# A split weight buffer in the Wo projection and a reordered quantization queue in the last stage of a transformer layer

**Profile.** One profiled execution on the slowest core, in us unless ns is written; L12 is line 12 of the kernel. 1 busy time (PEld: TensorE's weight loads), 2 busy tenths in 40 slices (PEclk: granted clock), 3 DMA queues, 4 the chain that ended last, 5 costly groups with the idle time before them and its releaser, 6 DMA issues.

```text
span 3535.5 us, 39682 instructions; the slowest of 8 cores (3511.7 to 3535.5 us)
## 1 busy us (share of the span) xinstructions
PE 2350.3 (66%) x12638; PEld 1172.8 (33%) x12872; DVE 2068.6 (59%) x2799; ACT 1577.1 (45%) x1925; POOL 1222.1 (35%) x904
## 2 busy tenths in 40 slices
PE   2987666564416888888878887888888864444460
PEld 1333444321103333333334443333333332222230
DVE  5001666314378777777777777777777764444425
ACT  5012555201336666666645555666666642223201
POOL 0221000000035555555555555555555533322210
PEclk9997666787657999999989988999999986666685
DMA  5641000132123333333223333333333311121114
GB/s 159 68 49 22 1 1 1 24 48 60 60 36 56 51 47 49 47 47 48 49 53 72 72 73 60 48 48 48 48 48 48 48 36 36 37 41 36 36 42 178
DMA packets 95086, 179.62 MB, mean 51 GB/s; under 512 B 9760, under 2 KB 34976, under 8 KB 90272
## 3 DMA queue, kind: packets, MB, share of 16 engines
q0 software_dynamic: 81984, 121.67, 23.3%
q1 hardware_dynamic: 5984, 30.21, 2.6%
q10 hardware_dynamic: 6912, 25.17, 1.8%
HBM read 273.48 MB, written 25.17 MB: 84 GB/s over the span
## 4 chain that ended last, share of the span: by engine, by line
PE 39%; DVE 16%; issue 16%; ACT 11%; POOL 9%; DMA 7%; ACTq 0%; DVEq 0%; POOLq 0%; SPq 0%
PE pps L935 14%; PE pjp L1026 8%; POOL RD L825 7%; DVE RD L819 4%; ACT RB L849 4%; PE wop L506 3%; POOL RB L825 2%; PE kvps L361 2%; PE aps L471 2%; PE qps L330 2%; DVE RB L811 2%; DMA RB<-wo 2%; DVE RB L819 2%; PE trc L840 2%; DMA ppart<-RG 2%
## 5 line engine op out<-in xcount | busy, mean ns | idle before, releaser
L935 PE MATMUL pps<-RC,RB 128*128 128x512 bf16 x3976 | 965.5, 402 | 11.0 <-issue 4.0
L825 POOL TENSOR_TENSOR RD<-RD 128x1024 bf16<-128x1024 bf16 x216 | 476.5, 2223 | 363.5 <-DVE RD L819 363.5
L935 PEld LDWEIGHTS pps<-RC,RB 128*128 128x128 bf16 x4096 | 419.5, 103 | 531.9 <-issue 109.9
L1026 PE MATMUL pjp<-RA,RB 128*128 128x512 bf16 x1989 | 482.7, 404 | 8.1 <-issue 3.8
L825 POOL TENSOR_TENSOR RB<-RB 128x1024 bf16<-128x1024 bf16 x168 | 467.1, 2797 | 18.4 <-DVE RB L819 17.1
L849 ACT ACTIVATE RB<-trc 128x1024 bf16<-128x1024 bf16 x272 | 278.2, 1023 | 207.9 <-PE trc L840 189.7
L766 POOL DMA_DIRECT2D RB<-wgu x128 | 71.7, 560 | 780.6 <-ACT RB L788 533.9
L777 DVE TENSOR_REDUCE qrow<-RD 128x16 f32<-128x1024 bf16 x216 | 256.9, 1214 | 139.7 <-DMA RD<-wp 95.6
L849 ACT ACTIVATE RB<-trd 128x1024 bf16<-128x1024 bf16 x112 | 114.6, 1023 | 481.4 <-PE trd L840 326.2
L1026 PEld LDWEIGHTS pjp<-RA,RB 128*128 128x128 bf16 x2048 | 211.4, 104 | 270.1 <-issue 61.7
L840 PE MATMUL trd<-idn_sb,RD 128*128 128x128 bf16 x640 | 78.2, 298 | 320.9 <-POOL RD L825 266.5
(11 more groups left out here) (140 smaller groups left out, 2818.1 us busy)
## 6 DMA issues: line engine op xcount, KB each, us to landing
RB<-wgu POOLq DMA_DIRECT2D x128, 256.0 KB, 4.3
RD<-wgu POOLq DMA_DIRECT2D x128, 256.0 KB, 6.9
RD<-wp POOLq DMA_DIRECT2D x88, 256.0 KB, 4.9
RB<-wp POOLq DMA_DIRECT2D x40, 256.0 KB, 4.3
RA<-x SPq DMA_DIRECT2D x8, 1024.0 KB, 12.8
RF<-wq POOLq DMA_DIRECT2D x64, 128.0 KB, 3.9
RB<-wo POOLq DMA_DIRECT2D x4, 2048.0 KB, 16.1
x2buf<-RA ACTq DMA_DIRECT2D x8, 1024.0 KB, 3.9
```

Source lines behind the costliest of these rows:

```text
L825: p.op("gpsimd", lambda eng, a=sc["qa"], m=sc["qms"], g=sc["qsg"]: eng.tensor_tensor(out=a, in0=m, in1=g, op=ALU.mult), reads=[("qms", k_) ...
L935: p.op("tensor", lambda eng, ps=ps, c=c, m=m, hcl=hcl, wv=wv: eng.matmul(ps[:, m * 512:(m + 1) * 512], lhsT=wv[:, c, hcl * 128:(hcl + 1) * ...
L1026: p.op("tensor", lambda eng, ps=ps, ci=ci, m=m, rb=rb: eng.matmul(ps[:, m * 512:(m + 1) * 512], lhsT=wsl[rb][:, ci * 128:(ci + 1) * 128], ...
```

**Timings so far.**

| what | value |
|---|---|
| median of 3 runs | 3537.74 us |
| profiled execution's own time | 3537.17 us |
| span of the profiled core (core 2) | 3535.5 us |
| TensorE matmuls busy | 2350.3 us, 66% |
| VectorE busy | 2068.6 us, 59% |
| ScalarE busy | 1577.1 us, 45% |
| GpSimd busy | 1222.1 us, 35% |
| chain that ended last | PE 39%, DVE 16%, issue 16%, ACT 11%, POOL 9%, DMA 7% |

**Reference program.**

```python
x = x + _layernorm(attn(_layernorm(x), Wq, Wk, Wv) @ Wo)
def ternary_quant(w_fp32, g=64):
    w = w_fp32.astype(jnp.bfloat16)
    w_g = w.reshape(-1, g)
    scale = jnp.clip(jnp.mean(jnp.abs(w_g), axis=-1, keepdims=True), 1e-08, None)
    q = jnp.clip(jnp.round(w_g / scale), -1, 1)
    w_hat = (q * scale).reshape(w.shape)
    return w + jax.lax.stop_gradient(w_hat - w)
gate, up = split(x @ ternary_quant(w_gate_up).T)      # 2 x 8192 x 2048 weights
hn = rms_norm(silu(gate) * up)
x = x + _layernorm(hn @ ternary_quant(w_proj).T)      # 2048 x 8192 weights
```

**Modification.** The scratch of attention (`pf`, `pb`, `pts`) moves to other regions, and the Wo buffer becomes two halves of eight row blocks each. Slice 0 is loaded at the start of attention, and each later slice after the matmuls of the slice before. In the last down stage a unit's steps are load (`a1`), Abs and Sign (`a2`), group sums to product (`b1`), and transposes with copy (`b2`); a fixed list orders them, with the load of a unit ahead of the transposes of the one before. A pass makes seven calls of `rstep` in place of six, one of them ahead of its matmuls. `emit_qA_g` is split into the functions below, and for the other slices the small scale operations on VectorE keep their order among VectorE's.

```diff
-        pf = [RBf[:, 8192 + i * WIN: 8192 + (i + 1) * WIN] for i in range(3)]
-        pb = [RB[:, 20224 + i * WIN: 20224 + (i + 1) * WIN] for i in range(3)]
-        pts = [RB[:, 22144 + i * WIN: 22144 + (i + 1) * WIN] for i in range(3)]
+        pf = [RFf[:, i * WIN:(i + 1) * WIN] for i in range(2)]
+        pb = [RF[:, 2560 + i * WIN: 2560 + (i + 1) * WIN] for i in range(2)]
+        pts = [REb[:, 6144 + i * WIN: 6144 + (i + 1) * WIN] for i in range(2)]
...
+        whalf = [RB[:, 16384:20480], RB[:, 20480:24576]]
+        wo_r = wo_d.rearrange("(c p) f -> p c f", p=128)
+
+        def wo_load(dsl, hf):
+            src = wo_r[:, hf * 8:(hf + 1) * 8, dsl * 512:(dsl + 1) * 512]
+            p.op("gpsimd", lambda eng, src=src, hf=hf: eng.dma_start(
+                out=whalf[hf].rearrange("p (c f) -> p c f", f=512), in_=src),
+                writes=[("wor", dsl, hf)] + ([("wor", dsl - 1, hf)] if dsl > 0 else []),
+                dma=True)
+
+        wo_load(0, 0)
+        wo_load(0, 1)
...
         for dsl in range(4):
-            src = wo_d.rearrange("(c p) f -> p c f", p=128)[:, :, dsl * 512:(dsl + 1) * 512]
-            p.op("gpsimd", lambda eng, src=src: eng.dma_start(out=woring, in_=src),
-                 writes=[("woring",)], dma=True)
...
-                        rhs=woring[:, c * 512:(c + 1) * 512],
+                        rhs=whalf[c // 8][:, (c % 8) * 512:(c % 8 + 1) * 512],
                         start=(c == 0), stop=(c == DC - 1)),
-                        reads=[("woring",)] + ([("wopf", me)] if c == 0 else []),
+                        reads=[("wor", dsl, c // 8)] + ([("wopf", me)] if c == 0 else []),
...
+            if dsl + 1 < 4:
+                wo_load(dsl + 1, 0)
+                wo_load(dsl + 1, 1)
...
         RSETS = [2, 3]
-        rst = {"a": 0, "b1": 0, "b2": 0}
+        NU = (NSLICE - RLIM) * 2
+        rseq = [("a1", 0), ("a2", 0), ("b1", 0), ("a1", 1)]
+        for u_ in range(1, NU):
+            rseq += [("b2", u_ - 1), ("a2", u_), ("b1", u_)]
+            if u_ + 1 < NU:
+                rseq += [("a1", u_ + 1)]
+        rseq += [("b2", NU - 1)]
+        rsi = [0]
+        rdone = {"b2": 0}
...
         def rstep():
-            if rst["b2"] < rst["b1"]:
-                jobs, sid = runit_jobs(rst["b2"])
+            if rsi[0] >= len(rseq):
+                return
+            stg, u = rseq[rsi[0]]
+            rsi[0] += 1
+            jobs, sid = runit_jobs(u)
+            if stg == "a1":
+                emit_qdma_g(jobs, RSETS)
+            elif stg == "a2":
+                emit_qA2_g(jobs, RSETS)
+            elif stg == "b1":
+                emit_qRED_g(jobs, RSETS)
+                emit_qTS_g(jobs, RSETS)
+                emit_qB1_g(jobs, RSETS)
+            else:
                 emit_qB2_g(jobs, RSETS, sid)
-                rst["b2"] += 1
-            elif rst["b1"] < rst["a"]:
-                jobs, sid = runit_jobs(rst["b1"])
-                emit_qB1_g(jobs, RSETS)
-                rst["b1"] += 1
-            elif rst["a"] < (NSLICE - RLIM) * 2:
-                jobs, sid = runit_jobs(rst["a"])
-                emit_qdma_g(jobs, RSETS)
-                emit_qA_g(jobs, RSETS)
-                rst["a"] += 1
+                rdone["b2"] += 1
...
                 pump_half_a()
+                if hhalf == 1:
+                    rstep()
                 rb = sid % RING
...
                 pump_half_b1()
                 if hhalf == 1:
+                    rstep()
                     rstep()
...
                 if hhalf == 1:
                     rstep()
                     rstep()
-                    rstep()
                 pump_half_b()
```

More of the change, by code:

```diff
@@ L491, in ano @@
             return RE[:, (t - 6) * D:(t - 5) * D]
-        woring = RB[:, 16384:16384 + DC * 512]
         sc_wo = ExitStack()
@@ L771, in emit_qdma, with emit_qRED_g @@
             qdma_done.add(sid)
-        def emit_qA_g(jobs, sets):
-            n = len(jobs)
-            for i in range(n):
+        def emit_qRED_g(jobs, sets):
+            for i in range(len(jobs)):
                 k_ = sets[i]
@@ L780, in emit_qA_g, with emit_qTS_g, emit_qA1_g, emit_qA2_g @@
                     reads=[("wnat", k_)], writes=[("qr", k_)])
+        def emit_qTS_g(jobs, sets):
+            for i in range(len(jobs)):
+                k_ = sets[i]
+                p.op("vector", lambda eng, a=qsc[k_]["qr"], b=qsc[k_]["qs"]: eng.tensor_scalar(
+                    out=b, in0=a, scalar1=1.0 / 64, scalar2=1e-8, op0=ALU.mult, op1=ALU.max),
+                    reads=[("qr", k_)], writes=[("qs", k_)])
+                p.op("vector", lambda eng, a=qsc[k_]["qs"], b=qsc[k_]["qt"]: eng.tensor_scalar_mul(
+                    out=b, in0=a, scalar1=THR),
+                    reads=[("qs", k_)], writes=[("qt", k_)])
+        def emit_qA1_g(jobs, sets):
+            emit_qRED_g(jobs, sets)
+            emit_qTS_g(jobs, sets)
+        def emit_qA2_g(jobs, sets):
+            n = len(jobs)
             for i in range(n):
@@ L790, in emit_qA_g @@
                     reads=[("wnat", k_)], writes=[("qsg", k_)])
[L791 to L798, removed]
         def emit_qA(sid):
-            emit_qA_g(qjobs[sid * 4:(sid + 1) * 4], SETS4)
+            jobs = qjobs[sid * 4:(sid + 1) * 4]
+            emit_qA1_g(jobs, SETS4)
+            emit_qA2_g(jobs, SETS4)
         def emit_qB1_g(jobs, sets):
@@ L1018, in build @@
                 else:
-                    assert rst["b2"] >= (sid - RLIM + 1) * 2, ("tail unit", sid)
+                    assert rdone["b2"] >= (sid - RLIM + 1) * 2, ("tail unit", sid)
                 pump_half_a()
+                if hhalf == 1:
+                    rstep()
                 rb = sid % RING
```

**Estimate beforehand.** The prediction took the last down stage to be bound by a serial quantization chain, latency rather than throughput, and the Wo projection by load waits. 3538 - 29 - 150 = 3359 us, 8 times in 10 between 3325 and 3400.

**Outcome.** Change in run time: -5.4%.

The changed kernel takes 3360.9 us, the median of 10 runs. Its time against the kernel before is 0.9455 (95% interval 0.9406 to 0.9505), so it is about 5.5% faster. Of the 10 runs of either kernel some are disturbed (the cores of one die take some per cent longer at a lower clock), so the kernel before has a median of 3568.63 us in this comparison; the ratio leaves those runs out, and without them the changed kernel has a median of 3358 us. The two profiled executions differ by 180.5 us: the span fell from 3535.5 us (core 2) to 3355.0 us (core 4).

What follows compares the result with a forecast made beforehand.

Steps and rivals of the forecast that it cites:

- 29 less from the Wo projection: Wo projection: TensorE's four idle waits for Wo loads shrink, 17 us at the first and 12 at the later ones.
- 150 less from the last down stage: Last down stage: fourteen passes in 394 us plus two bare ones make 427 us, against 577 before.
- The sum of the stage: Last down stage: four successive passes take about 20, 30, 30 and 35 us instead of 43 each, about 29 a pass.
- shifted steps: Last down stage: seven steps, 1.75 units, a pass shift their place, so some units quantize under the 16 us of matmuls.
- The step that failed: Last down stage: loading weights a unit ahead takes the 4 us load off the serial chain.
- My terms for a unit: Last down stage, a unit's serial chain: load 4.0 us, Abs to product 6.9, product to transposes and matmuls 6.4.
- 17 us for the first load: Wo projection: the first Wo load lands during attention, so its wait of about 17 us goes.
- 4 for each later one: Wo projection, later loads: half 0 starts about 2 us early, its eight matmuls run during half 1; 12 us together.
- The forecast's other case: Last down stage: TensorE meets unfinished units at each transpose; only 26 us less here, about 3483 in all; within 2%: 0.04.

**Why the prediction was right.**

I forecast 3359 us, 29 less from the Wo projection and 150 less from the last down stage. The measured median is 3360.9 us, the ratio 0.9455 (0.9406 to 0.9505).

**The main cause.** In the last down stage one pass computes 128 of the outputs, and the weights of 12 slices are quantized in 24 units. The units share one scratch, so they form a serial chain of 16 to 17 us each. In the kernel before, one unit of each pass ran after the matmuls had ended, ahead of the next, and the other had its comparisons on VectorE behind the addition that needs the results of the pass's matmuls. No unit was finished under the matmuls, and 24 units took 511.5 us, 21.3 each. The change calls the quantization twice between the matmuls and that addition where it called it once, and its list and seventh call shift the steps from pass to pass. Then units are quantized while the matmuls run, and 24 units take 399.0 us, 16.6 each.

Each part was run by itself. The stage, from its first matmul to the start of its last, as the median of the eight cores (us), with the lowest and highest core:

| kernel | stage | cores |
|---|---|---|
| before | 575.3 | 575.0 to 576.3 |
| before, with the one call moved ahead of the addition | 457.0 | 455.9 to 463.1 |
| changed, with that call put back behind the addition | 473.1 | 472.5 to 473.6 |
| changed | 425.7 | 422.2 to 429.2 |

Moving the call alone gives 118 us, the list and the seventh call without it 102, both together 150. The two overlap, since both put a unit under the matmuls, so no fixed share of the gain belongs to either. In kernel time the changed kernel with that call put back took 3401.7 us, 44 more than with it.

**The rest of that stage.** The new list has four steps a unit and seven calls a pass, so the units spread over 14 passes, where they filled 12. The matmuls of two more passes lie beside the chain, and the passes without units behind it shrink from four (63.9 us) to two (30.6). By the traces of the slowest cores this is worth 33 us; against the kernel with only the call moved the whole change is 26.9 us shorter in the stage (456.5 less 429.6), because its units take 5.7 us longer together. The number of calls was not varied by itself, so this part is read from the traces and not isolated.

**The sum of the stage.** I walked the queue through four passes and forecast 20, 30, 30 and 35 us, 115 in all. The trace has 16.6, 35.0, 31.5 and 33.4 in the round of four that begins at 2965.8 us and 16.5, 33.8, 31.7 and 33.7 in the next, 116 in each. That shifted steps let units run under the matmuls, which cuts a pass to 29 us on average, was right. That the sum hit within 1 us is in part luck: the first pass came out 3.5 us shorter than forecast and the second 4 to 5 longer, with a load of 7.25 us in its chain (from 3098.03 us) that the next point is about.

**The step that failed.** The forecast stands, but one step of it does not. I took 4 us off each unit because the list names its load ahead of the transposes of the unit before. Nothing of that came. GpSimd issues the loads, and it takes no part in the transposes; on its queue the load stands right behind the products in both kernels. The timeline of GpSimd, the kernel before:

```profile
3070.86 5.03 POOL L825 TENSOR_TENSOR RD<-RD 128x1024 bf16<-128x1024 bf16 x2 [21.21 <-DVE RD L819]
3075.84 1.12 POOL L766 DMA_DIRECT2D RD<-wp  x2
```

And the changed kernel:

```profile
3075.87 5.03 POOL L847 TENSOR_TENSOR RD<-RD 128x1024 bf16<-128x1024 bf16 x2 [10.73 <-DVE RD L841]
3080.86 1.13 POOL L778 DMA_DIRECT2D RD<-wp  x2
```

VectorE waited 95.4 us for these loads before and 99.3 after, and in the chain that ended last their share of the units' stretch rose from 1.8% to 17.6%. With the load really ahead of the products on GpSimd the wait fell to 6.2 us and the units took 28 us less. My terms for a unit (4.0 for the load, 6.9 and 6.4 for the rest) give 13.3 us without the load; the units took 16.6. What made up for it is that a unit whose load starts right ahead of the block of matmuls can run through the whole of it, in the pass of 16.5 us that I had put at 20. The Trainium skill, in Trainium Architecture — The Big Picture, section Inside one NeuronCore, says that each engine has its own instruction stream and that they meet only at semaphores; the two pairs of rows agree: a step moved past work of other engines alone moved nothing.

**The Wo projection.** I forecast 17 us for the first load and 4 for each later one, 29 in all. The first matmul came 23.3 us earlier, of which 5.5 us arose ahead of attention (first score matmul at 331.2 and 325.7 us); no line ahead of attention was changed, and the cores of the kernel before alone differ by 10.5 us there (320.7 to 331.2). That leaves 17.8 us. The later borders gave 11.0 together (168.4 less 157.4), 3.7 each. By the mean of all eight cores it is 16.5 and 9.6, 26 in all. With the Wo part alone the kernel was 21 us faster (12 to 30), and the mean of its cores shows 17.0 and 8.6. The forecast of 29 lies at the upper end of that.

**Why it did not end within 2%.** The forecast's other case had TensorE still meeting an unfinished unit at each transpose, with 24 units at 21 us. Before, TensorE waited for GpSimd's products ahead of all 48 groups of transposes, 264.8 us in all; in the changed kernel it waited ahead of 27 of them, 141.7 us, and the units take 16.6 us. (The sum of that case was off: 24 x 21 + 2 x 16.5 is 537 us, 40 less than 577 and not 26, so it would have ended at 3469 us.) The share of TensorE's matmuls in the chain that ended last fell in the units' stretch from 36.2% to 19.6%, but this share does not measure the gain: with the load ahead of the products it is 51.8%, in the fastest kernel of all.

**What to carry to other kernels.**

Where a serial side job runs beside matmuls, look for the instruction of the main work that stands ahead of its next step on the same engine and waits for the matmuls; one step moved past it was worth 119 us in the stage here, of a kernel of 3538. Shifting the steps against the passes can do much of the same (102 us). Reordering a program did something here only where two instructions of one engine changed places: to bring a load forward, move it past that engine's own work (28 us), not past the work of others (nothing). Spread such a job over all the passes that its deadlines allow, so that few matmuls are left to run alone behind it (33 us by the traces, not tried by itself).

**What the runs showed of the hardware.**

In the Wo projection the eight matmuls of half 0 start while half 1 is on its way. TensorE had been idle for 10 us, and they ran at the lower clock. The windows of the changed kernel, of the end of a slice, the wait, the eight matmuls and what follows (columns: window, its length, busy time and instructions of PE, PEld, DVE, ACT and POOL, granted TensorE clock, DMA share, GB/s):

```profile
715.00:729.00 14.00, 13.89 (x64) 6.25 (x64) 2.77 (x4) 0.00 (x0) 0.87 (x1) 1.00 0.01 1
730.00:739.00 9.00, 0.00 (x0) 0.00 (x0) 0.04 (x1) 0.00 (x0) 0.60 (x1) 0.61 1.01 129
739.00:744.00 5.00, 3.57 (x8) 1.02 (x8) 0.00 (x0) 0.00 (x0) 0.00 (x0) 0.50 1.15 185
744.00:760.00 16.00, 15.06 (x60) 6.51 (x62) 2.70 (x4) 0.00 (x0) 0.00 (x0) 0.84 0.01 1
```

The granted clock was 1.00 (2.4 GHz) at the end of the slice and 0.50 (1.2 GHz) in the eight matmuls, which took 446 ns each (3.57/8) where a run of 49 takes 219 (10.74/49). By the blocks of the timeline, what is left of a slice behind them takes 27.3 us in the mean of three slices (27.61, 28.13, 26.06), where a whole slice behind its load took 30.1 before (29.88, 30.64, 29.82). So the early start brought 2.8 us a border, and 1.1 more came from the second half being there that much sooner after the slice's end than the whole load was (15.3 against 16.4 us).

The halves took long to land: 10.6 to 16.6 us for 1 MB, 12.9 in the median, two of them under way at a time. The Trainium skill, in DMA: Bandwidth & Descriptors, section Anatomy of one DMA — SWDGE (gpsimd) path, gives about 2.0 us plus the bytes at 436 GB/s, by which a half would take an estimated 4.4 us, or 6.8 by the 2 MB of float32 that it reads. The trace does not agree: even the shortest took 10.6 us. Whether the other half under way, the cast or the other seven cores' loads of the same rows make the difference was not tried.
